# Projection to q, k and v: one fp32 matmul against three float32r matmuls of high and low parts

### What does this kernel compute?

```python
qkv = x @ Wqkv + bqkv                       # (512, 256) @ (256, 768), the part that is changed
q, k, v = split(qkv, 3)
qf, kf = features(q), features(k)           # unit vectors, projection by omega, exp
out = causal_linear_attention(qf, kf, v)    # in chunks of 128 tokens
x = layernorm(x + out @ Wout + bout)
x = layernorm(x + mlp(x))                   # 512 -> 1024 -> 1024 -> 256, relu
```

### Which lines change?

The weights and the turned x are each split into a float32r high part (a ScalarE copy) and a float32r low part (a VectorE subtraction: the value less its high part). Each fp32 matmul of `project_in` becomes three float32r matmuls into the same PSUM bank: high by high, high by low and low by high. The low part of the turned x (`low_in`) is made on VectorE, for the next sequence between `residual2` and the last `residual` of a turn, and it is VectorE that now marks the bank as drained. The weights land in the memory of `h0`, and `sq` shares the memory of `probs`. What is left out below are declarations.

```diff
@@ tiles
-        wqkv_sb = sb("wqkv_sb", [P, KT, 3 * EMBED])
+        wqkv_hi = sb("wqkv_hi", [P, KT, 3 * EMBED], F32R)
+        wqkv_lo = sb("wqkv_lo", [P, KT, 3 * EMBED], F32R)
-        xT = sb("xT", [P, KT, T])
+        xT_hi = sb("xT_hi", [P, KT, T], F32R)
+        xT_lo = sb("xT_lo", [P, KT, T], F32R)
-        sq = sb("sq", [P, 2, 2 * EMBED])
+        sq = probs[:, 0:2, :, :].rearrange("p a h t -> p a (h t)")
+        wqkv_raw = h0[:, :, :, :].rearrange("p k s t -> p (k s t)").bitcast(F32)[:, 0:KT * 3 * EMBED].rearrange(
+            "p (k n) -> p k n", k=KT)
@@ block.sync
-            sp.dma_start(wqkv_sb[:, :, :], wqkv.rearrange("(k p) n -> p k n", p=P)).then_inc(wqkv_loaded, 16)
-            sp.dma_start(bqkv_sb[:, :], bqkv.partition_broadcast(P)).then_inc(wqkv_loaded, 16)
+            sp.dma_start(wqkv_raw, wqkv.rearrange("(k p) n -> p k n", p=P)).then_inc(wqkv_loaded, 16)
+            sp.dma_start(bqkv_sb[:, :], bqkv.partition_broadcast(P)).then_inc(bqkv_loaded, 16)
@@ block.scalar
             def copy_in(a):
                 for k in range(KT):
                     filled(act, USE_XT + k, a)
-                    act.activation(xT[:, k, :], ring[USE_XT + k][:, :], ACT.Copy
-                                   ).then_inc(ring_drained[USE_XT + k], 1)
+                    act.activation(xT_hi[:, k, :], ring[USE_XT + k][:, :], ACT.Copy).then_inc(xT_high, 1)
...
+            act.wait_ge(wqkv_loaded, 16)
+            act.activation(wqkv_hi[:, :, :], wqkv_raw, ACT.Copy).then_inc(wqkv_high, 1)
             copy_in(0)
@@ block.vector
+            def low_in(a):
+
+                for k in range(KT):
+                    dve.wait_ge(xT_high, a * KT + k + 1)
+                    tt(xT_lo[:, k, :], ring[USE_XT + k][:, :], xT_hi[:, k, :].bitcast(F32), ALU.subtract
+                       ).then_inc(ring_drained[USE_XT + k], 1)
...
                 if a is not None and more:
+                    low_in(a + 1)
                     residual(TT - 1, a, steps)
...
-            dve.wait_ge(wqkv_loaded, 32)
+            dve.wait_ge(wqkv_high, 1)
+            tt(wqkv_lo[:, :, :], wqkv_raw, wqkv_hi[:, :, :].bitcast(F32), ALU.subtract).then_inc(wqkv_split, 1)
+            low_in(0)
+            dve.wait_ge(bqkv_loaded, 16)
             dve.wait_ge(consts_made, CONSTS)
             sequence(None, 0, True, 0, V_FIRST)
@@ block.tensor, project_in
                     for k in range(KT):
-                        ins = mm(ring[n % RING][:, 0:hi - lo], xT[:, k, t * P:(t + 1) * P],
-                                 wqkv_sb[:, k, lo:hi], start=(k == 0), stop=(k == KT - 1))
+                        for x_part, w_part in ((xT_hi, wqkv_hi), (xT_hi, wqkv_lo), (xT_lo, wqkv_hi)):
+                            ins = mm(ring[n % RING][:, 0:hi - lo], x_part[:, k, t * P:(t + 1) * P],
+                                     w_part[:, k, lo:hi], start=(k == 0 and w_part is wqkv_hi and x_part is xT_hi),
+                                     stop=(k == KT - 1 and x_part is xT_lo))
...
             turn_in(0)
-            pe.wait_ge(wqkv_loaded, 32)
+            pe.wait_ge(wqkv_split, 1)
             sequence(None, 0, 1)
```

More of the change, by code:

```diff
@@ L24 @@
 F16 = mybir.dt.float16
+F32R = mybir.dt.float32r
 I32 = mybir.dt.int32
@@ L199, in build @@
         wqkv_loaded = sem("wqkv_loaded")
+        bqkv_loaded = sem("bqkv_loaded")
         w_loaded = sem("w_loaded")
@@ L204, in build @@
         consts_made = sem("consts_made")
+        wqkv_high = sem("wqkv_high")
+        wqkv_split = sem("wqkv_split")
+        xT_high = sem("xT_high")
         om_cleared = sem("om_cleared")
```

### What did one profiled run look like?

One profiled execution on the slowest core, in us unless ns is written; L12 is line 12 of the kernel. 1 busy time (PEld: TensorE's weight loads), 2 busy tenths in 40 slices (PEclk: granted clock), 3 DMA queues, 4 the chain that ended last, 5 costly groups with the idle time before them and its releaser, 6 DMA issues.

```text
span 1605.3 us, 34633 instructions
## 1 busy us (share of the span) xinstructions
PE 1446.0 (90%) x13208; PEld 879.0 (55%) x13208; DVE 1255.1 (78%) x2652; ACT 673.7 (42%) x1156; POOL 313.7 (20%) x544
## 2 busy tenths in 40 slices
PE   4679989999898999999999898999989899998977
PEld 2354745647465564746547374564746556474644
DVE  5587887968879697877968788786887969788773
ACT  2617245261632627154261724627154261714511
POOL 4303040210404012040301304022040401304010
PEclk8589999999999999999999999999999999999999
DMA  4000000000000000000000000000000000000000
GB/s 108 11 1 14 2 26 0 13 13 0 26 0 23 3 13 13 1 27 2 13 13 7 19 0 26 0 14 14 2 26 0 13 13 13 13 0 14 1 14 13
DMA packets 23382, 21.14 MB, mean 13 GB/s; under 512 B 4648, under 2 KB 22952, under 8 KB 23336
## 3 DMA queue, kind: packets, MB, share of 16 engines
q1 hardware_dynamic: 23072, 20.45, 4.0%
q10 hardware_dynamic: 264, 0.00, 0.0%
HBM read 12.06 MB, written 8.39 MB: 13 GB/s over the span
## 4 chain that ended last, share of the span: by engine, by line
issue 72%; POOL 17%; PE 4%; DVE 3%; ACT 1%; POOLq 1%; DMA 0%; SPq 0%; DVEq 0%
POOL xn L374 3%; POOL xres L385 2%; PE fring L964 2%; POOL rn L371 2%; POOL rn_t L367 2%; POOL rn_t L369 2%; POOL y L396 2%; POOL rn_t L365 2%; POOL y L399 1%; POOLq L114 1%; PE fring L976 1%; ACT feat L487 1%; ACT feat L492 1%; DMA bqkv_sb<-in_bqkv 0%; PE ring L922 0%
## 5 line engine op out<-in xcount | busy, mean ns | idle before, releaser
L964 PE MATMUL fring<-h,w 128*128 128x512 f16 x2048 | 479.1, 380 | 0.0
L964 PEld LDWEIGHTS fring<-h,w 128*128 128x128 f16 x2048 | 187.7, 98 | 255.4 <-issue 52.1
L396 POOL TENSOR_TENSOR y<-y,mv 128x512 f32<-128x512 f32 x30 | 31.7, 1058 | 1068.1 <-DVE rs L544 1068.1
L687 DVE TENSOR_TENSOR probs<-ring,causal 128x512 f32<-128x512 f32 x256 | 163.0, 684 | 61.6 <-PE ring L1016 61.6
L431 ACT ACTIVATE h<-fring 128x512 f16<-128x512 f32 x192 | 115.9, 604 | 179.5 <-PE fring L964 160.1
L487 ACT ACTIVATE feat<-ring,cst 128x512 f32<-128x512 f32 x256 | 187.8, 800 | 5.8 <-PE ring L999 5.8
L922 PE MATMUL ring<-wqkv_sb,xT 128*128 128x512 f32 (+1 forms) x512 | 180.0, 505 | 8.5 <-issue 5.0
L809 DVE TENSOR_SCALAR feat<-feat,cst 128x512 f32<-128x512 f32 x128 | 70.0, 547 | 146.9 <-ACT feat L492 146.9
L1016 PE MATMUL ring<-feat 64*128 64x128 f32 x2048 | 160.3, 290 | 16.3 <-DVE probs L687 9.8
L492 ACT ACTIVATE feat<-feat,cst 128x512 f32<-128x512 f32 x256 | 173.7, 746 | 0.0
L637 DVE SCALAR_TENSOR_TENSOR h<-fring,h 128x512 f16<-128x512 f32 x192 | 129.4, 686 | 50.0 <-ACT h L431 46.0
(11 more groups left out here) (137 smaller groups left out, 1995.7 us busy)
## 6 DMA issues: line engine op xcount, KB each, us to landing
x_land<-in_x SPq DMA_DIRECT2D x16, 512.0 KB, 3.3
out<-y SPq DMA_DIRECT2D x16, 512.0 KB, 2.9
h<-in_k SPq DMA_DIRECT2D x1, 1024.0 KB, 8.8
wqkv_sb<-in_Wqkv SPq DMA_DIRECT2D x1, 768.0 KB, 6.4
h<-in_k SPq DMA_DIRECT2D x1, 512.0 KB, 7.0
bqkv_sb<-in_bqkv SPq DMA_DIRECT2D x1, 384.0 KB, 8.0
xln<-in_omega SPq DMA_DIRECT2D x16, 16.0 KB, 4.2
wout_sb<-in_Wout SPq DMA_DIRECT2D x1, 256.0 KB, 2.7
```

The costliest lines, as they stand in the source:

```text
L687: tt(probs[:, 2 * half + odd, :, :], ring[n % RING][:, :].rearrange("p (h t) -> p h t", h=4), causal[:, :].unsqueeze(1).to_broadcast([P, 4 ...
L964: ins = mm(fring[n % F_RING][:, :], w1[:, k, m * P:(m + 1) * P], h0[:, k, part, :], start=(k + part == 0), stop=(k == HT - 1 and part == 1))
```

### How fast was the old version?

| | before |
|---|---|
| time, median of 3 executions | 1607.06 us (1606.99 to 1616.52) |
| profiled execution, span | 1605.3 us |
| TensorE busy (matmul) | 1446.0 us, 90% |
| VectorE busy | 1255.1 us, 78% |
| ScalarE busy | 673.7 us, 42% |
| GpSimd busy | 313.7 us, 20% |
| mean granted TensorE clock | 0.978 |

### Faster or slower?

The edit cost 1.8% of the run time.

| | before | after |
|---|---|---|
| time, median of 4 executions | 1607.03 us | 1638.10 us (1636.67 to 1638.89) |
| ratio after to before | | 1.0178 (95% interval 1.0148 to 1.0208) |
| profiled execution, time and span | span 1605.3 us | time 1637.53 us, span 1635.8 us |
| mean granted TensorE clock | 0.978 | 0.970 |

The kernel became slower by about 2%. The ratio takes in an execution of 1616.52 us of the kernel before; by the two medians it is 1.0193.

The account below looks back on a forecast made before the run. The prediction took VectorE's fixed-order chain, not TensorE, to set the pace where the change acts. It summed 1607 + 16 for the loop + 4.5 for the start to about 1627 us, 8 in 10 between 1608 and 1652.

Parts of the forecast that it names:

- TensorE's saving would not reach the end: Projection in the loop: the 2.6 to 3 us saved per sequence falls into waits for VectorE, so almost nothing shortens the kernel.
- a float32r pass runs like an fp16 one: TensorE's projection: assumed pace of the new matmuls, 1.89 us for eight passes of 512 columns.
- 5.8 us for three tiles: TensorE's projection in a loop turn: three tiles take about 5.8 us in place of 8.12.
- 2.6 to 3: TensorE's projection: time saved per sequence, in us, over the three tiles and the fourth.
- The price of a turn: VectorE in the loop, ahead of the layer-norm scales: two subtractions from PSUM add about 1.28 us per sequence.
- The 2 us that the prediction took off: Loop's return: 2 us off the +18 us of fourteen turns, for few turns where VectorE already waits for TensorE.
- 16 were forecast: Loop total, in us: +18 for fourteen turns, less 2 for waits at the loop's return.
- +4 to +5 us: Start of the kernel: VectorE's first qk moves from 15.74 to about 20.3 us, as projection needs the split weights.
- The forecast of the split itself: Start, on VectorE: after its constants at about 15.7 us, weights (about 1.7 us) and x (1.28) end near 18.7.
- lower clock from more idle time: TensorE in the loop: more short idle stretches could lower its clock, some us a turn; no chance of its own given.

### Why was the prediction right in direction and range, and short by 11 us?

It forecast 1627 us, between 1608 and 1652, slower; measured were 1638.1 us against 1607.0. The main cause is two subtractions of 128x512 that make the low part of x (its fp32 value less its float32r copy) on VectorE in each turn of the loop, ahead of the layer-norm scales, in a chain of VectorE's work on which TensorE waits. With these left out of the loop, and the three float32r matmuls kept, the span was 19.8 us shorter (1616.0 against 1635.8), two thirds of the loss of 30.5 us: their own time and the long turns that came with them. With like subtractions alone put into the kernel before, which nobody waits for, a common turn rose from 95.29 to 96.33 us, where the changed kernel has 96.35.

- That TensorE's saving would not reach the end was right. Its projection of three tiles went from 8.12 to about 6.5 us, and its waits for VectorE and at the loop's return grew by as much and more. With the cheap matmuls and no subtractions in the loop a common turn took 95.56 us, not below 95.29.
- That a float32r pass runs like an fp16 one was nearly right. Passes of 512 columns start 0.23 us apart, and eight fp16 passes of 512 columns take 1.89 us. The forecast of 5.8 us for three tiles does not follow from that row: they hold 18 passes of 512 and 18 of 256 columns, as much as 27 of 512, which is 6.4 us at 1.89 us for eight, and measured were 6.5. The saving was about 2.0 us per sequence (1.6 in three tiles, 0.4 in the fourth) where 2.6 to 3 were forecast, and nothing hung on it. The Trainium skill, page "FP8 and Floating Point Precision", section "TensorE Precision Notes", says that true FP32 takes four passes and that reduced-precision FP32 is read as four bytes and cut to FP22. That three products take about four fifths of the fp32 time here (6.5 of 8.12 us) is near the three quarters that follow from the page's count, an estimate; no run here shows the bits.
- The price of a turn, 1.28 us for the two subtractions, was slightly too high: a common turn grew by 1.06 us. In VectorE's timeline the pair pushes the next instruction back by 1.18 us (504.44 to 505.62), as each instruction starts before the last has quite ended; where the other 0.12 us go is not shown. Fourteen turns of the loop at 1.06 give 14.8 us, and the first sequence 1.2, of which 1.0 stays when the subtractions are left out. The 2 us that the prediction took off for turns in which VectorE waits for TensorE at the loop's return did come off: two turns of the kernel before were longer by 2.1 us together after such a wait, and the changed kernel's turns pay nothing for it. So the loop without the long turns came to 13.9 us, where 16 were forecast.
- The step that failed most plainly is the start: "+4 to +5 us", measured 8.2 us (GpSimd's first addition to the residual, by which turns are counted, at 44.21 in place of 35.99 us). The forecast of the split itself held (weights and x done at 18.6 us, TensorE's first pass at 18.87), but it priced only VectorE's first q and k. Before, TensorE had projected for six microseconds while VectorE was still at its constants, so the second tile was ready when VectorE had done the first. Now the two start together, TensorE at half clock: VectorE takes its first tile at 21.91 in place of 15.74 us and its second at 25.02 in place of 16.68. Moving the split ahead of the constants brought TensorE's start from 18.87 to 12.45 us and the span from 1635.8 to 1629.2 us.
- The largest missed term is the clock. The prediction named lower clock from more idle time only as a rival, and left it out of the sum. Six of the last 14 turns are 1.6 us longer than the others, 9.6 us in all: TensorE's granted clock falls to 1.2 GHz after it has idled 2.14 us for xs (the fp16 parts of q and k, made by ScalarE and VectorE), and is back at 2.4 GHz some 3 us later. The kernel before had no such drop behind that wait. The lighter projection is not needed for it: with VectorE's subtractions alone and the full fp32 projection there were six such turns too. Eight useless matmuls in front of the wait took all of them away and 7.4 us of span. The Trainium skill, page "TensorE: Matmul & The Clock Gate", section "HAM oscillation — how this bites in real kernels", tells of a kernel whose clock falls in every tile after a wait of about 3 to 5 us for a DMA. This trace agrees in kind, and here a shorter wait, 2.1 us for VectorE, is followed by a drop in six turns of 14.

The terms as measured: 8.2 us for the start, 13.9 for the loop and 9.6 for the clock drops, less 1.2 behind the last turn, are the 30.5 us between the spans; the forecast had 4.5, 16 and nothing. That it missed by only 11 us is in part luck, as the loop's term was 2 us too high.

Why the drops come in some turns and not in others is open. The wait for xs is 2.15 us in the kernel before too. In the traces kept, one of each kernel, drops behind it come only in kernels whose common turn is 96.3 us (with or without the float32r matmuls), and not in the two with 95.29 and 95.56 us. What other executions lose to the clock is not traced: the longest of the kernel before, 1622.09 us, had a mean granted clock of 0.968, where those up to 1611 us had 0.974 to 0.977.

### What carries over to other kernels?

Before an engine is relieved, find what ends its waits in that stage: TensorE was 90% busy over the span, yet in the stretch that was changed VectorE was busy 12.9 of 13.6 us and TensorE waited for it, so work moved to VectorE cost nearly its full time (1.06 us a turn for 1.28 us of subtractions) and work saved on TensorE gave nothing. Preparation that a split of weights adds at the start belongs ahead of everything in that engine's order that waits for a later transfer; here the split could begin at 9.23 us, the constants ahead of it waited until 11.49 us for theirs, and the order alone was worth 6.6 us. And where TensorE idles about 2 us in each turn, look at the granted clock by windows: a few useless matmuls in front of the wait can be cheaper than the half clock behind it.

### What did the runs show of the hardware that was not expected?

The loop got longer on TensorE, by 16 matmul records per sequence (48 for the projection in place of 32), and a wait came with it. TensorE now idles 2.1 to 2.6 us at the loop's return in each of the 13 turns, and the instruction queue moved 137 packets of 16 KB in place of 38, about seven more per turn. Where the low part was left out of the loop, so that x was ready early, TensorE still idled (its waits from 150 to 1400 us):

```profile
PE ring L944 <- issue: 30.2, 13, 2.6
```

The kernel before, the same stretch:

```profile
PE ring L922 <- issue: 5.0, 2, 2.6
```

What the idle time costs depends on the drop behind it and on what lies beside it. In the kernel before, the two turns with it had a drop and were 1.0 and 1.1 us longer, as the fp32 projection then runs at half clock. With the float32r matmuls and no subtractions in the loop a drop followed in 11 of 13 turns and cost 0.27 us each. In the changed kernel VectorE's chain is longer, and three of its long turns have such a drop as well without being longer than the other long ones. With the eight useless matmuls six of 13 turns had one, and it cost nothing. The Trainium skill, page "Runtime: NRT & Kernel Launch", section "Instruction fetch mechanics", says that instructions are fetched in blocks of 16 KiB by a DMA queue of the engine's own, and that a taken branch to a target outside what is held waits for a fetch. The packets agree (2.24 MB in 137), and so does the place of the idle time; that the fetch is what TensorE waits for was not tested by itself.
